# Record sums of a graph kernel: the first of two groups moved ahead, and the chunks of edges laid anew

### What is the reference?

```python
h = relu(layernorm(x))
# layer 0: x_p = h[src], x_f = h[dst]
fwd = concat([x_f, x_p, edge_attr], axis=1)      # 80 wide
bwd = concat([x_p, x_f, edge_attr], axis=1)
flow = relu(concat([fwd, bwd]) @ Wf1 + bf1) @ Wf2 + bf2
total = segment_sum(flow, concat([dst, src]), 12500)
x = x + relu(total @ Wn1 + bn1) @ Wn2 + bn2
# layer 1
h = relu(layernorm(x))
x = x + segment_sum(h[dst], src, 12500)
```

### What does the change do?

In a round with two groups, PE computes the first group's sums right after the counts, and the second group's after the edge sums as before; DVE takes the first group's step between the positions and the edge sums. A round with one group is as it was. The chunks, in tiles, were 520, 408, 344, 291 and are 480, 400, 336, 347; `I0` goes from 42 to 40. The windows stay 84 (26, 22, 19, 17 of the chunks before; 25, 21, 19, 19 now), of which 62 before and 64 now lie in iterations.

```diff
-CHUNKS = (520, 408, 344, -(-E // P) - 1272)
+CHUNKS = (480, 400, 336, -(-E // P) - 1216)
...
-I0 = 42
+I0 = 40
...
                     counts(i, r, first)
+                    if s is not None and PLAN[r] == 2:
+                        sum_records(s, sum(PLAN[:r]))
                     if not last or r < R - 1:
                         expand(j, k)
                     sums(i, r, first)
                     if s is not None:
-                        for m in range(sum(PLAN[:r]), sum(PLAN[:r + 1])):
-                            sum_records(s, m)
+                        sum_records(s, sum(PLAN[:r + 1]) - 1)
...
                 for r in range(R):
                     positions(i, r, first)
                     ahead = (i, r + 2) if r < R - 2 else None if last else (i + 1, r + 2 - R)
-                    m0 = sum(PLAN[:r])
-                    add_and_prepare(i, r, first, ahead, None if s is None or start and r == 0 else (s * SG + m0 - 1) * U)
+                    m = sum(PLAN[:r + 1]) - 1
+                    if s is not None and PLAN[r] == 2:
+                        sum_step(s, m - 1, adds=not (start and m == 1), behind=i * R + r)
+                    add_and_prepare(i, r, first, ahead, None if s is None or start and r == 0 else (s * SG + m - 1) * U)
                     if s is not None:
-                        for m in range(m0, m0 + PLAN[r]):
-                            sum_step(s, m, adds=not (start and m == 0), behind=i * R + r + 1 if m == m0 else None)
+                        sum_step(s, m, behind=i * R + r + 1)
```

### Where does the old version spend its time?

How to read it: one execution, slowest core, us unless ns; L and a number is a source line. 1 busy time by engine, 2 the same in 40 slices (tenths; PEclk the granted TensorE clock), 3 DMA queues, 4 the chain that set the end, 5 groups by cost and what they waited for, 6 DMA issues and landing times. The chain is left out here.

```text
span 9744.9 us, 143213 instructions
## 1 busy us (share of the span) xinstructions
PE 5060.5 (52%) x26515; PEld 4387.7 (45%) x26518; DVE 3977.3 (41%) x17557; ACT 1485.4 (15%) x4904; POOL 4688.4 (48%) x4832
## 2 busy tenths in 40 slices
PE   3566556556555556555555555667513334334345
PEld 2455445445545445445445444556402233334245
DVE  5333333333444444444444444557503333334334
ACT  1222222222222212212212222210100000000000
POOL 2555555555544444444444444320175664664641
PEclk8555565555666666666666666665655555555555
DMA  5000000000111111111111111112100000000000
GB/s 124 19 19 19 19 19 19 19 19 19 31 30 27 30 29 26 30 30 30 27 29 30 27 29 30 27 26 47 27 13 9 11 12 8 11 12 7 11 8 9
DMA packets 520190, 236.15 MB, mean 24 GB/s; under 512 B 416590, under 2 KB 494381, under 8 KB 518982
## 3 DMA queue, kind: packets, MB, share of 16 engines
q0 software_dynamic: 153824, 119.45, 6.5%
q1 hardware_dynamic: 365334, 95.45, 5.3%
q10 hardware_dynamic: 624, 17.76, 0.5%
HBM read 169.42 MB, written 82.41 MB: 26 GB/s over the span
## 5 line engine op out<-in xcount | busy, mean ns | idle before, releaser
L654 POOL DMA_INDIRECT records<-rec,pos x1664 | 1652.7, 993 | 2786.5 <-DVE pos L1366 2200.1
L686 POOL DMA_INDIRECT ring<-h_rows,ring x1568 | 1497.7, 955 | 1499.6 <-DMA h_rows<-ring 469.4
L644 POOL DMA_INDIRECT ring<-h_rows,sidx x1568 | 1527.4, 974 | 514.7 <-issue 477.8
L951 PE MATMUL bank<-wdst,ring 96*128 96x128 f32 x3328 | 993.5, 397 | 659.4 <-ACT ring L747 625.5
L1351 DVE TENSOR_TENSOR acc<-acc,bank 128x65 f32 x3680 | 807.4, 219 | 1279.8 <-issue 911.9
L1360 DVE TENSOR_TENSOR prod<-bank,q_row 128x392 f32<-128x392 f32 x416 | 235.7, 567 | 2202.8 <-remote 1509.9
L951 PEld LDWEIGHTS bank<-wdst,ring 96*128 96x128 f32 x3328 | 799.9, 295 | 685.0 <-issue 684.9
L1091 PE MATMUL bank<-ring,ohd 128*128 x2016 | 481.8, 403 | 1083.5 <-DVE ohd L1547 783.7
L1351 DVE TENSOR_TENSOR xs<-xs,bank 128x32 f32 x2016 | 375.9, 186 | 1585.6 <-issue 1227.2
L1091 PEld LDWEIGHTS bank<-ring,ohd 128*128 128x128 f32 x2016 | 448.9, 327 | 1116.4 <-issue 1116.4
L952 PE MATMUL bank<-wsrc,cmb 113*128 113x128 f32 x3328 | 948.4, 383 | 0.0
(11 more groups left out here) (237 smaller groups left out, 7277.4 us busy)
## 6 DMA issues: line engine op xcount, KB each, us to landing
ring<-records SPq DMA_DIRECT2D x84, 804.0 KB
cmb<-by_d_ea SPq DMA_DIRECT2D x1664, 8.0 KB
records<-rec,pos POOLq DMA_INDIRECT x1664
ring<-h_rows,sidx POOLq DMA_INDIRECT x1568
ring<-h_rows,ring POOLq DMA_INDIRECT x1568
by_d_ea<-in_ea ACTq DMA_DIRECT2D x8, 1579.0 KB, 18.4
records<-tail_rec SPq DMA_DIRECT2D x4, 804.0 KB
h_rows<-h SPq DMA_DIRECT2D x1, 2496.0 KB, 18.8
```

The source lines that it names most:

```text
L644: nc.gpsimd.indirect_dma_start(out=hring[:, m * W + r * U + u, :], out_offset=None, in_=h3_rows, in_offset=bass.IndirectOffsetOnAxis(ap=si ...
L654: nc.gpsimd.indirect_dma_start(out=records, out_offset=bass.IndirectOffsetOnAxis(ap=pos[:, r, u:u + 1].bitcast(U32), axis=0), in_=rec[:, r ...
L686: nc.gpsimd.indirect_dma_start(out=h2g[:, t % (RING * W), :], out_offset=None, in_=h2_rows, in_offset=bass.IndirectOffsetOnAxis(ap=dst_til ...
L951: nc.tensor.matmul(p, cmb_dst[:, r % 2, u, :], wdst[:, :], start=True, stop=False)
```

### What were the times without the change?

| what | value |
|---|---|
| median of 3 runs | 9745.19 us (9742.91 to 9750.33) |
| profiled execution, its own time | 9746.42 us |
| its span in the trace | 9744.9 us |
| PE matmuls busy | 5060.5 us (52%) |
| PE weight loads busy | 4387.7 us (45%) |
| DVE busy | 3977.3 us (41%) |
| ACT busy | 1485.4 us (15%) |
| POOL busy | 4688.4 us (48%) |

### What was expected?

It took PE's wait for DVE's one-hots as the window's surcharge, with the plain iteration as floor. 5 us over 64 iterations (320 us) plus 22 us for two windows gave 342 us less: 9405 us, range 9260 to 9660.

### What happened to the run time?

The kernel now needs 2.8% less time.

The changed kernel takes 9469.92 us (9463.45 to 9471.33, 8 runs), the kernel before 9740.46 us: a ratio of 0.9723, 95% interval 0.9713 to 0.9734, 270 us less. Forecast were 9405 us, in a range of 9260 to 9660. The profiled execution's span fell from 9744.9 to 9472.6 us, 272.3 us.

What follows compares the result with a forecast made beforehand.

Steps and rivals of the forecast that it cites:

- the cause named in the prediction: Two-group rounds: PE waits at the second group's matmuls for one-hots DVE builds behind the edge sums, some 7.6 us a round.
- The gain per iteration, forecast at 5 us: Iterations with a window: DVE's step ahead of the edge sums saves 5 us each, 320 us over 64 iterations.
- 7.2 us as the most that could come: Two two-group rounds of an iteration: some 3.6 us leave the path in each, up to 7.2 us an iteration.
- a floor: Iteration without a window, 55.8 us: one with a window, 66.3 us, cannot get shorter than this.
- The 22 us for the two windows moved from the end: New chunks move two windows from the end into iterations: 2 x (16.7 - 5.5) = 22 us saved.
- price of 5.5 us: Cost taken for each of the two moved windows inside an iteration, against 16.7 us alone at the end.
- The way to a slower kernel: Matmuls ahead of the expansion, adds ahead of edge sums delay the next hidden layer: 2 us in 128 rounds, 9980 us; slower 0.12.
- the first groups' matmuls: PE's first group in two-group rounds, 1.97 us, fills a time in which PE would wait.

### Why was the prediction right, and which terms were off?

**The main cause.** In the record sums PE sums a group of four tiles with one-hots that DVE builds. In the rounds with two groups PE, which runs in program order, stood before the second group until DVE had built its one-hots, and DVE came to them only behind the sums of the edges. With DVE's step ahead of the edge sums the one-hots are there earlier: from the end of the positions to PE's second group it was 8.4 us in the mean before and is 4.0 us now. With DVE's step moved alone (and the new chunks) the kernel took 9497.21 us, 0.9759 of the kernel before; with PE's first group moved alone (and the new chunks) 9768.45 us, 1.0041; with both moved and the old chunks 9470.48 us, 0.9731, which is the whole change (0.9723). So the cause named in the prediction is shown. The Trainium skill, page "PSUM — Partial Sum Buffer", section "Engine vs sequencer instructions", says that ScalarE's, VectorE's and GpSimdE's queues are strictly first in, first out, and that matmuls start and complete in program order; the traces agree, since the one-hots moved with their place in the program (8.4 to 4.0 us) and PE's later work stood behind the blocked group.

**The gain per iteration, forecast at 5 us, was 4.3.** The prediction took 7.2 us as the most that could come (3.6 us in each of two rounds) and cut it to 5 for a floor; no row gave the size of that cut, so that it came near is partly luck. An iteration with a window went from 65.2 to 60.9 us. By PE's rows, between 4000 and 5500 us, an iteration was 37.9 us of matmuls, 18.5 of idle time ahead of the record sums, 7.7 ahead of the expansion (the matmuls that need ACT's transposed one-hots) and 2.2 of other idle time, 66.3 in all; it is now 41.8, 7.0, 13.3 and nearly nothing, 62.1. So the idle time ahead of the record sums fell by 11.5 us, more than forecast. Of these, 5.6 came back ahead of the expansion and 3.9 as longer matmuls (434 against 370 ns for one of the hidden layer): by the starts of their rows, 42% of the hidden layer's matmuls fell into a granted clock of 2.4 GHz before, and less than 1% do now.

**What came back ahead of the expansion is not time of ACT.** The rows name ACT, but from ACT's relu, the first work that needs PE's hidden layer, to the end of the transposed one-hots it was 3.1 us a round before and is 2.4 now. What grew, from 0.9 to 3.8 us a round, is the time from the end of PE's last hidden-layer row to that relu, which starts 0.02 us (median) behind the semaphore update of that matmul. So this idle time is in good part PE's hidden layer, which ends later than its rows say (last section).

**What a window still costs is in good part DVE's work.** It cost 9.5 us over a plain iteration before the change (65.2 - 55.7) and costs 4.9 now (60.9 - 56.0). In a kernel that leaves out three quarters of PE's weight loads and matmuls in the record sums (the one matmul left runs over one tile repeated four times), PE's matmul time fell from 41.8 to 35.8 us an iteration, and a window still cost 5.2 us; the ratio to the kernel before went from 0.9723 to 0.9668, an estimated 0.8 us an iteration. In a kernel that leaves out three of the four tiles in DVE's adds and one-hots it cost 2.6 us, and the ratio was 0.9509. Both ran on chips on which the changed kernel did not run, and on which a plain iteration took 54.7 and 54.8 us. Below that is the plain iteration, which the prediction called a floor: its rounds pass from PE's hidden layer to ACT and back, and PE waits there for ACT 270.7 us ahead of the hidden layer in the 17.9 plain iterations between 1000 and 2000 us of the kernel before:

```profile
L951 PE MATMUL bank<-wdst,ring 96*128 96x128 f32 x576 | 191.5, 436 | 270.7 <-ACT ring L747 270.7
```

That this loop through ACT is what sets the plain iteration fits these waits but was not tried.

**The 22 us for the two windows moved from the end did not come.** With the chunks and `I0` alone the kernel took 9736.08 us, 1.0004 of the one before (0.9993 to 1.0016); with the new order it took 9470.48 us with the old chunks and 9469.92 with the new. The price itself was about right for the new order: set against the trace with the new order and the old chunks, the changed kernel saves 35.0 us between iteration 103 and the last one-hot of a record, and its two windows cost 9.8 us in the iterations (forecast 5.5 each). What was left out took these 25 us back. The first positions begin 8.0 us later; 40 plain iterations took 56.0 us each in place of 55.7, some 11 us; and what follows the last one-hot took 6.8 us more, though it varies as much between traces with the same chunks. The later start is there in all six traces with the new chunks (158.0 to 159.6 us, against 151.2 and 153.3 in the two with the old). It lies in the histograms of the chunks ahead of the loop: there DVE waits 11.3 to 11.5 us ahead of the third chunk's one-hots for PE's histogram of the first chunk, against 1.0 us with the old chunks. PE's matmuls of that histogram come there one to three at a time, up to 1.1 us apart, from 113 to 124 us of the changed kernel's trace; what holds them up was not tried. The sum of the prediction also has 10 us twice: it counts the gain of 5 us for 64 iterations, but the two new ones had it in their price of 5.5 us already.

**The way to a slower kernel** that was named, work put ahead of the expansion without a saving, did happen where PE's first group was moved alone: 0.4% slower (0.3 to 0.5). The expansion began there 1.3 us a round behind the end of ACT's transposed one-hots, against 0.4 us with the chunks alone. It was sized at 2 us in each of 128 rounds, 256 us; it measured 34 us in all. Together with DVE's step the same move is a small gain, 60.9 against 61.3 us an iteration: the first groups' matmuls, which the prediction took at 1.97 us each from a row of a second group, gave 0.4 us an iteration.

### What carries over to other kernels?

Where two engines pass work back and forth in program order, look at what stands ahead of the *producer's* instruction on its own queue: moving the producer's step ahead of other work on its queue was worth 2.4% here by itself (2.7% together with the consumer's move), and moving the consumer alone cost 0.4%. Do not book the whole wait as the gain: of 11.5 us of idle time that left one matmul, 5.6 turned up ahead of the next and 3.9 as longer matmuls, and the stage without the extra work was only 9.5 us shorter. Before a wait is put down to the engine that a row names, look at what that engine itself waits for: the idle time that the rows gave to ACT followed PE's own late end. And price a piece of work that changes its place by an experiment of its own: the chunks, good for 22 us on paper, were worth nothing.

### What was not expected of the hardware?

PE's matmuls in the stretch grew from 37.9 to 41.8 us an iteration though they are the same ones. The granted clock, whose levels here are 1.2 and 2.4 GHz, went only from 0.64 to 0.61 of full speed in that stretch, but its full level lies elsewhere. Before, 42% of the hidden layer's matmuls and 59% of the edge sums' have rows that start at 2.4 GHz; now it is less than 1% and 3%. A row of the hidden layer is 278 ns long at the full level and 427 ns at the half. PE's matmul share of the stretch rose from 57 to 67% as its waits shrank, but the share alone does not tell the clock: with one tile in place of four in DVE's steps it was 70% at a clock of 0.63, in the plain iterations 60% at 0.58, and in the windows alone 70% at 0.50. With PE's first group moved alone, where PE waits as before, the clock was 0.64, with DVE's step moved alone 0.60. What decides at which instructions the full level is granted was not tried.

The starts of ACT show that PE's work ended later than its rows say. The waits of ACT, 4000 to 5500 us (us in total, times, longest), in the kernel before and in the changed one:

```profile
ACT rf L758 <- PE bank L952: 733.8, 64, 25.8
ACT rf L758 <- remote: 149.1, 20, 11.6
```

```profile
ACT rf L758 <- remote: 991.0, 89, 13.6
...
ACT rf L758 <- PE bank L952: 24.1, 4, 6.4
```

The relu L758 waits for PE's hidden layer, and in the kernel before most of this wait was put down to it; now nearly all is "remote", here a semaphore's update that stands far behind the end of any instruction that makes it. In four rounds from 5014 us on the update came 2.9 to 5.4 us behind the end given to the last matmul of the hidden layer; over the whole stretch it was 3.8 us in the mean, against 1.0 before. The Trainium skill, page "Perfetto Trace Analysis", section "Tensor Engine Instruction (MATMUL, LD_WEIGHTS)", says that the end of a matmul in a profile is worked out from the instruction's size and a delay of SBUF and not observed, so that its time is a model; this trace agrees, with a gap of 3.8 us in the mean in this stretch. PE's idle and busy times above are to be read with that in mind; the times of iterations, which go by DVE's starts, are not touched by it.
